# Other data in the dummy products and a new order of the first loads, bias and mean products in an eight-core attention and expert kernel

## The diff under test

GpSimd writes a 128x128 matrix of integers whose bits, read as f32, are many different numbers from 1.0 upwards. The first two dummy products still read ones; the other seven read this matrix, as weights and as moving data. The first pair of tokens is loaded ahead of image 1. The product that spreads the output and gate biases goes behind the key projections of pair 1, and its copy on ScalarE behind the exponential of pair 0's keys. `scale_input(1)` on GpSimd goes ahead of `add_bias(0)`. The product for the means of the query weights goes between the two key tiles of pair 3, and `weights_in(1)` on VectorE behind the statistics of pair 2.

```diff
--- before.py
+++ after.py
@@ -32,6 +32,7 @@
 ACCS = 5
 EXPERT_BANKS = 3
 WARM_UP = 9
+FLAT = 2
 B_COLS = 3 * C + E + 1
 B_ROW = P - 1
 GATE_OPS = 8
@@ -80,6 +81,7 @@
 
         ident = sb("ident", [P, P])
         ones = sb("ones", [P, P])
+        varied = sb("varied", [P, P], mybir.dt.int32)
         mask = sb("mask", [P, K2, P])
         zeros = sb("zeros", [P, E])
         neg_one = sb("neg_one", [P, 1])
@@ -199,6 +201,7 @@
         tm_loaded = [sem(f"tm_loaded{p}") for p in range(PAIRS)]
         y_stored = sem("y_stored")
         const_set, ones_set, pad_set = sem("const_set"), sem("ones_set"), sem("pad_set")
+        varied_set = sem("varied_set")
         w_pair_set, w_mean_done, w_set_in = sem("w_pair_set"), sem("w_mean_done"), sem("w_set_in")
         wo_mean, wo_set, bo_mean_set = sem("wo_mean"), sem("wo_set"), sem("bo_mean_set")
         bias_spread, bias_set = sem("bias_spread"), sem("bias_set")
@@ -257,8 +260,8 @@
 
             load_projection(0, wk)
             load_image(0)
+            load_tokens(0)
             load_image(1)
-            load_tokens(0)
             load_image(2)
             load_image(3)
             load_tokens(1)
@@ -282,6 +285,7 @@
 
         @block.gpsimd
         def _(gp):
+            gp.iota(varied[:, :], [[30011, P]], base=0x3F800000, channel_multiplier=34567).then_inc(varied_set, 1)
             gp.memset(b_pad[0:B_ROW, :], 0.0).then_inc(pad_set, 1)
             gp.memset(ident[:, :], 0.0).then_inc(const_set, 1)
             gp.wait_ge(const_set, 1)
@@ -411,8 +415,8 @@
                     add_pair(s)
 
             scale_input(0)
+            scale_input(1)
             add_bias(0)
-            scale_input(1)
             scale_input(2)
             scale_input(3)
             add_bias(1)
@@ -580,11 +584,11 @@
                 if s == TILES - 1:
                     weights_out(s)
 
+            key_centres()
             projection_biases()
-            other_biases()
-            key_centres()
             normalise(0)
             keys_exp(0)
+            other_biases()
             normalise(1)
             output_bias()
             keys_exp(1)
@@ -877,9 +881,9 @@
             input_stats(1)
             weight_pairs(1)
             keys_map(0)
+            input_stats(2)
             weights_in(1)
             keys_out(1)
-            input_stats(2)
             input_stats(3)
             keys_map(1)
             input_means()
@@ -929,8 +933,11 @@
 
             def warm_up(n):
                 all_ones = nc.const_aps.tensor(1.0, [P, P], F32)
-                for _ in range(n):
+                for _ in range(FLAT):
                     pe.matmul(p_kv[:, 0:P], all_ones, all_ones, start=True, stop=True)
+                pe.wait_ge(varied_set, 1)
+                for _ in range(n - FLAT):
+                    pe.matmul(p_kv[:, 0:P], f32(varied[:, :]), f32(varied[:, :]), start=True, stop=True)
 
             def spread_biases(to, at):
                 pe.wait_ge(ones_set, 2)
@@ -954,10 +961,10 @@
                 pe.wait_ge(cm_loaded[0], 16)
                 product(k_banks[0][:, t * C:(t + 1) * C], [(x_in[:, 0, k, half(t)], wkq_t[:, 0, k]) for k in range(K2)]).then_inc(k_projected, 1)
 
-            def project_keys(p):
+            def project_keys(p, tiles=2, at=0):
                 pe.wait_ge(w_set_in, K2)
                 pe.wait_ge(cm_loaded[p], 16)
-                for t in range(2 * p, 2 * p + 2):
+                for t in range(2 * p + at, 2 * p + at + tiles):
                     project(t, 0, k_banks[p], k_projected)
 
             def project_queries(p, tiles=2, at=0):
@@ -1152,11 +1159,12 @@
             weight_means(0)
             project_first_keys(1)
             spread_biases(p_bkq, slice(0, 2 * C))
+            project_keys(1)
             spread_biases(p_bog, slice(2 * C, B_COLS))
-            project_keys(1)
             project_keys(2)
+            project_keys(3, 1)
             weight_means(1)
-            project_keys(3)
+            project_keys(3, 1, 1)
             add_keys(0)
             project_queries(0)
             project_queries(1)
```

## The computation

```python
x = x + _L0_conv_ref(_ln_c(x), wq, bq, wk, bk, wv, bv, wo, bo)   # linear attention over 1024 positions
t = _to_tokens(x)
t = t + _L0_ffn_ref(_ln_t(t), W_gate, b_gate, W_thr, b_thr, W_exp, b_exp)   # 8 gated experts
x = _from_tokens(t, x)

# _L0_conv_ref, b=8 images, c=256 channels, 8 heads of 32, L=1024
Q = elu(to_heads(conv1x1(x, wq, bq))) + 1
K = elu(to_heads(conv1x1(x, wk, bk))) + 1
V = to_heads(conv1x1(x, wv, bv)) / L
KV = einsum('bhld,bhlv->bhdv', K, V)
Z = 1 / (einsum('bhld,bhd->bhl', Q, K.sum(axis=-2)) + EPS)
out = conv1x1(einsum('bhld,bhdv,bhl->bhlv', Q, KV, Z) * L, wo, bo)

# _L0_ffn_ref, on each token
gate = softmax(x @ W_gate + b_gate); thr = sigmoid(x @ W_thr + b_thr) * 0.25
w = relu(gate - thr); w = w / sum(w)
result = sum over e of w[e] * (x @ W_exp[e] + b_exp[e])
```

## Where the time went without the edit

| | |
|---|---|
| time, median of 3 runs | 104.74 us (104.29 to 104.92) |
| profiled execution | 104.23 us; span 102.4 us on core 7 |
| spans of the cores | 92.1, 92.0, 94.8, 92.2 us (die 0); 101.8, 101.8, 102.4, 102.4 us (die 1) |
| TensorE busy, core 7 | 97.9 us, 96% |
| chain that ended last | TensorE 90%, VectorE 5% |
| granted TensorE clock, core 7 | 1.00 in 5 to 10 us, 0.93 in 10 to 12 us, 0.81 from 12 us to the end |
| TensorE idle on core 7 from 12.00 to 12.70 us | 0.7 us, the longest after its start |

### Its profile

How to read it: one execution, slowest core, us unless ns; L and a number is a source line. 1 busy time by engine, 2 the same in 40 slices (tenths; PEclk the granted TensorE clock), 3 DMA queues, 4 the chain that set the end, 5 groups by cost and what they waited for, 6 DMA issues and landing times.

```text
span 102.4 us, 1716 instructions; the slowest of 8 cores (92.0 to 102.4 us)
## 1 busy us (share of the span) xinstructions
PE 97.9 (96%) x474; PEld 85.4 (83%) x474; DVE 72.8 (71%) x230; ACT 45.5 (44%) x133; POOL 58.0 (57%) x121
## 2 busy tenths in 40 slices
PE   7999799999999999999999999999999999999980
PEld 7978488888896888898898889889889889888870
DVE  1125999799569839799795788865866756778571
ACT  5006656999285656331545164155073253362200
POOL 6503846967128485620699956669718528438600
PEclk9999888888888888888888888888888888888888
DMA  3989998920000000000000101001001001001011
GB/s 83 188 250 320 338 265 274 351 80 0 0 6 0 0 0 0 3 0 0 6 0 0 51 0 51 3 0 58 0 0 50 1 0 51 0 0 51 6 54 51
DMA packets 4235, 6.64 MB, mean 65 GB/s; under 512 B 417, under 2 KB 1665, under 8 KB 4226
## 3 DMA queue, kind: packets, MB, share of 16 engines
q1 hardware_dynamic: 4224, 6.53, 21.1%
q10 hardware_dynamic: 2, 0.00, 0.0%
HBM read 5.49 MB, written 1.05 MB: 64 GB/s over the span
## 4 chain that ended last, share of the span: by engine, by line
PE 90%; DVE 5%; issue 2%; DVEq 0%
PE bank L921 67%; PE bank L977 8%; PE bank L933 4%; PE bank L1014 2%; PE bank L1041 2%; DVE acc_last L854 2%; DVE qz L722 2%; PE bank L939 1%; PE bank L946 1%; PE bank L990 1%; PE bank L1108 1%; PE bank L1096 1%; DVE bank L711 1%; PE bank L983 1%; DVE y L854 0%
## 5 line engine op out<-in xcount | busy, mean ns | idle before, releaser
L921 PE MATMUL bank<-we_hi,n_hi 128*128 128x512 f32 (+2 forms) x82 | 25.1, 392 | 0.0
L921 PE MATMUL bank<-we_hi,n_lo 128*128 128x512 f32 (+2 forms) x82 | 23.9, 377 | 0.0
L921 PE MATMUL bank<-we_lo,n_hi 128*128 128x512 f32 (+2 forms) x82 | 23.9, 377 | 0.0
L921 PEld LDWEIGHTS bank<-we_lo,n_hi 128*128 128x128 f32 x82 | 16.4, 219 | 2.0
L921 PEld LDWEIGHTS bank<-we_hi,n_lo 128*128 128x128 f32 x82 | 16.4, 219 | 2.0
L921 PEld LDWEIGHTS bank<-we_hi,n_hi 128*128 128x128 f32 x82 | 15.3, 220 | 0.8
L802 DVE SCALAR_TENSOR_TENSOR acc<-bank,w_scale,acc 128x256 f32<-128x256 f32 x28 | 13.5, 481 | 1.6 <-PE bank L921 1.1
L384 POOL TENSOR_TENSOR triple<-bias_sum,x_in 128x256 f32<-128x256 f32 x7 | 5.1, 732 | 8.9 <-ACT x_in L560 8.9
L522 ACT ACTIVATE square<-x 128x256 f32<-128x256 f32 x8 | 3.3, 417 | 14.1 <-DVE x L739 14.1
L921 PE MATMUL bank<-q_w,x_in 128*128 128x256 f32 x32 | 9.3, 436 | 0.0
L527 ACT ACTIVATE n_hi<-bank 128x256 fp32r<-128x256 f32 x8 | 3.1, 385 | 13.5 <-PE bank L1041 13.5
(11 more groups left out here) (134 smaller groups left out, 199.9 us busy)
## 6 DMA issues: line engine op xcount, KB each, us to landing
we_raw<-in_w_gated SPq DMA_DIRECT2D x3, 512.0 KB, 11.2
x_in<-in_x_cm SPq DMA_DIRECT2D x4, 256.0 KB, 5.7
x_tok<-in_x_tm SPq DMA_DIRECT2D x4, 256.0 KB, 7.5
out_x<-y SPq DMA_DIRECT2D x8, 128.0 KB, 1.8
we_raw<-in_w_gated SPq DMA_DIRECT2D x1, 522.0 KB, 9.4
wkq_t<-in_wk SPq DMA_DIRECT2D x1, 256.0 KB, 3.0
wkq_t<-in_wq SPq DMA_DIRECT2D x1, 256.0 KB, 7.4
wv_t<-in_wv SPq DMA_DIRECT2D x1, 256.0 KB, 7.4
```

The costliest lines, as they stand in the source:

```text
L921: m = pe.matmul(to, a, b, start=first and n == 0, stop=last and n == len(terms) - 1)
```

## Forecast, written ahead of the run

The prediction took TensorE to bound the kernel, busy for 96% of core 7's span. It summed 104.74 - 0.7 (hole) + 0.2 (image 1) to about 104.2 us, and predicted 104.1 us, range 102.6 to 105.2 us.

## Timing with the edit

Run time went down by 10.4%.

The change measured 0.896 of before (95% interval 0.892 to 0.900). In this measurement the kernel before took 104.83 us (six executions, 104.29 to 105.14) and the kernel after took 94.02 and 94.08 us in two of its six executions; in the other four, which took 102.46, 102.96, 103.42 and 107.53 us, some cores ran at a granted clock of 0.82 to 0.86, and the comparison leaves those four out, though not the executions of before at 104 to 105 us, of which the profiled one shows a whole die at 0.83. The median of all six of after is 102.71 us.

The account below looks back on a forecast made before the run.

Parts of the forecast that it names:

- the hole ahead of the product for the query weights' means: TensorE's one real hole on core 7, 0.70 us at 12.00 us, waiting for `w_pair`; forecast to go, about -0.7 us.
- waiting on image 1: Image 1 lands one load later while its keys start some 0.4 us sooner; allowed +0.1 to +0.3 us.
- One reason for the hole's end: Tokens asked for one load earlier, beside moving the product one key tile later, so it should wait for nothing.
- a time of 94 to 97 us if no die fell: Case of no die falling: near die 0's spans plus 2 us between span and time; about one chance in five.
- soften the step to real data: Varied dummies might soften TensorE's step from ones to real data, so no die falls: 94 to 97 us.
- bring the fall forward: Varied dummies might load TensorE earlier: a fall at 8 us rather than 11 us would cost about 0.6 us more.

## Review

### Why the prediction was wrong

**The main cause.** The measured 104.8 to 94.0 us is the clock of TensorE and hardly the work. The profiled execution of before had a whole die at 0.81 from 10.4 to 11.2 us on and ended with that die at 102.4 us, while three of the four cores of the other die were through at about 92 us and the fourth at 94.8 us; the profiled execution of after had no such core and ended at 92.2 us. The slower die went from 102.1 to 91.9 us, the die with a whole clock in both from 92.2 to 91.7 us. So of the 10.8 us about 0.5 us is shorter work and about 10 us is a fall of the clock that the compared executions of after did not have. It is not a gain that each execution gets: in 4 of the 6 executions of after some cores ran at a mean clock of 0.82 to 0.86 (called fallen cores here) and the time was 102.5 to 107.5 us, and the kernel before ran at 94.5 to 96.5 us in 17 of 23 and in 7 of 11 executions of two later rounds of runs. Run beside before again, the change was worth 0%, 0.5% and 1.2%.

**The sum of the work was about right, one term of it too small.** The prediction took 0.7 us off for the hole ahead of the product for the query weights' means and added 0.2 us for waiting on image 1, 0.5 us in all. With the order changed and the dummies left on ones, the comparison of executions without fallen cores gave 0.4% of about 95 us, 0.4 us; on another chip it gave 0.7% of 97.2 us, 0.7 us, and the whole change 0.5 us, and on a third the whole change gave 1.1 us. A trace of the old order with varied dummies beside one of the new order with dummies on ones shows both terms: a hole of 0.5 to 1.4 us, 0.74 us in the mean, gone on every core, and waits of 0.3 to 1.1 us for image 1 come on five of eight, 0.41 us in the mean and not 0.1 to 0.3 us. The stretch that holds both, from the first bias product to the query projections, became 0.3 us shorter. The wait also has a tail: in one execution of after a core waited 2.06 us for image 1 and the kernel took 95.74 us instead of 94.1 us. One reason for the hole's end was wrong: the statistics did start 0.7 us sooner, but `w_pair`, which the product reads, came at 12.79 us instead of 12.21 us, because a table load of 1.28 us on ScalarE had moved behind ScalarE's wait for the statistics and so into VectorE's chain. So it is the move of the product behind the next key tile that closed the hole, as the rows show it; no run has that move alone.

**The step that failed** is the weight of the clock. The prediction saw that a whole die held 0.999 and 92.2 us in the very same execution, named a time of 94 to 97 us if no die fell, and gave it one chance in five "as nothing in this trace shows it". It took 104.1 us for the likeliest case, as if the fall were a property of the kernel that the change would keep. A die that runs the same program at full clock was the sign that the fall is an event that comes or does not. With an outcome that has two values, 94 and 104 us, a range of 102.6 to 105.2 us around one of them was no statement about the other. The median of all six executions of after, 102.7 us, does lie in that range, because four of them had fallen cores; the two at 94.0 and 94.1 us are the outcome to which the prediction gave one chance in five, at the time that it named. Which of the two a measurement meets was a matter of luck, on both sides: the six executions of before were all at 104 to 105 us, a time that in later rounds only executions with fallen cores had.

**The reason named for the clock also failed.** The prediction looked to the dummies' data: varied data might soften the step to real data, or bring the fall forward. With varied dummies in the old order, 5 of 12 executions had fallen cores, beside 6 of 23 of before, and the time of the others was 95.13 against 95.17 us. So the data did not keep the clock up; that they make the fall a little likelier is not excluded by such counts. With the new order and dummies on ones, 0 of 12 had fallen cores, beside those same 6 of 23, and with both parts of the change, in another round, 0 of 7 beside 4 of 11 of before. Over these two rounds that is 0 of 19 with the new order and 15 of 46 with the old one; if the order did not matter and the executions were independent, so few would come in about 1 of 400 draws of 19 out of those 65. In the first measurement the new order had fallen cores in 4 of 6 executions, and the old one, by its times, in 6 of 6. So the order seems to make the fall rarer, which is a count and not a shown cause, the data do not, and nothing that was tried prevents it.

The Trainium skill, in "TensorE: Matmul & The Clock Gate", section "Seeing it yourself", tells of a peak-current limiter that takes a die to 13/16 of its clock within about 5 to 20 us once three of its cores run dense products, and of all-ones operands that don't trip it. The level of 0.81 and the first falls at 10.4 to 19.4 us of the span agree. Pairs of cores that fell alone, and cores that came back at 28 to 36 us with TensorE still busy, do not agree with a whole die that is held down while the load lasts; there the measurement decides. By that rule varied dummies would load the limiter sooner than ones. The runs show at most a little of it: with the new order and in one round of runs, the falls began at 12.7 to 14.6 us with ones and at 12.6 to 13.4 us with the varied data, one execution of each, and with the old order 5 of 12 executions had fallen cores with varied data and 6 of 23 with ones.

**What stays open.** Which part of the order makes the fall rarer was not isolated: the closed hole, the bias product that now stands between two groups of key products, or the image that comes later. Nor is it known why chips, or the same chip at another time, are in one condition or another: in two rounds all cores of every traced execution fell and came back, and in two others most executions kept every clock whole or nearly so while in some a pair of cores fell and stayed. Chance is not excluded for the first measurement's two executions at 94 us against none.

### What to carry to other kernels

When the cores of one execution differ in their granted clock and are otherwise alike, the kernel has two times, and one should forecast both with the chance of each, from the spans of the whole and of the fallen cores. Judge a small change on executions with the same clocks, and on more than one chip or hour: the same edit measured 10.4%, 1.2%, 0.5% and nothing. A product that waits for a chain on another engine is best moved behind work that is ready; bringing the chain's first load forward can be eaten by what then joins the chain.

### What the runs showed of the hardware

- Cores fall in pairs (0 and 1, 2 and 3, 4 and 5, 6 and 7), not only as a die. Of the 16 executions of the later rounds in which cores stayed fallen, 15 had one pair at a mean clock of 0.82 to 0.85 and the other six cores at 0.99 to 1.00, and one had a whole die down. In the trace of before the pair 4 and 5 fell at 10.4 to 10.6 us and the pair 6 and 7 at 11.0 to 11.2 us. In a round in which all cores fell and came back, with varied dummies in the old order, cores 0 to 5 fell at 12.5 to 13.0 us and the pair 6 and 7 only at about 19.3 us, here in the lines of core 6 (window, us, TensorE busy and its instructions, granted clock, DMA share, GB/s):

```profile
14.00:16.00 2.00, 1.48 (x8) 1.00 0.87 216
18.00:20.00 2.00, 2.00 (x11) 0.94 0.97 334
32.00:40.00 8.00, 7.83 (x39) 0.91 0.01 3
```

- A fallen clock can come back while TensorE stays busy: in the six traces of two rounds, in which nearly every execution took 96 to 102 us, at 28 to 36 us, with TensorE busy in nearly all of that stretch. It can also fall again: in one of the two rounds some cores of one die went back to 0.81 for 4 to 8 us at about 41 us, at 67 us or at both. In the trace of before it stayed at 0.81 to the end. The same chip number showed the first condition in one round and, a quarter of an hour later, executions with every clock whole beside others with a pair fallen to the end.
- A fall of the clock costs less than its ratio. Core 7 of before, at 0.81 from 11.2 us on, took about 10 us more for what core 7 of after did in 81 us, 13% and not the 23% of 1.00 over 0.81. From 30 to 40 us it ran 44 products instead of 55, which is 0.80, but from 40 to 90 us 263 instead of 295, which is 0.89. The 1.1 us that TensorE stood idle there at the whole clock is a small part of that, and the rest stays open.
- A hole may cost more than its length, but does not always. In the same trace of varied dummies in the old order the hole ahead of the product for the query weights' means grew to 1.84 us on core 0. Its granted clock went to 0.81 at 13.0 us, within the hole, and to 0.50, which is the lower level of 1.2 GHz, at 14.8 us, 1.1 us after its end, and eight key products took 3.36 us instead of the 1.89 us of a core at the whole clock. Core 5 went the same way around a hole of 1.80 us. But core 2 of before, at a clock of 1.00, had holes of 1.84 and 1.79 us within 6 us and kept 1.00, so a hole of this length alone does not bring it about. TensorE's timeline and the windows of core 0:

```profile
13.71 0.78 PE L953 MATMUL bank<-w_pair,cen_n 128*128 128x256 f32 x2 [1.84 <-issue]
14.32 3.36 PE L925 MATMUL bank<-k_w,x_in 128*128 128x256 f32 x8
```

```profile
14.00:16.00 2.00, 2.00 (x7) 0.61 0.84 202
16.00:18.00 2.00, 2.00 (x6) 0.50 1.00 366
```
